# Ternary weights of a gated feed-forward block: rounded and signed in their natural layout, then transposed in bf16

**Trace summary.** How to read it: one execution, slowest core, us unless ns; L and a number is a source line. 1 busy time by engine, 2 the same in 40 slices (tenths; PEclk the granted TensorE clock), 3 DMA queues, 4 the chain that set the end, 5 groups by cost and what they waited for, 6 DMA issues and landing times.

```text
span 151.0 us, 3079 instructions
## 1 busy us (share of the span) xinstructions
PE 119.7 (79%) x995; PEld 62.4 (41%) x999; DVE 112.8 (75%) x282; ACT 92.0 (61%) x173; POOL 93.6 (62%) x168
## 2 busy tenths in 40 slices
PE   4964939459989975974888989797998899999552
PEld 4953728335545623423344423132323344343331
DVE  6986972954759884795998996542798978877881
ACT  3141744937959887486787889878544265335441
POOL 5359986579049367768985367844656875557610
PEclk9999995985589999999999999999999999999999
DMA  5599500000000000000000000000000011110112
GB/s 131 113 382 415 182 4 0 0 0 11 0 2 0 11 0 4 4 0 4 0 8 0 1 10 7 7 0 0 0 0 7 0 35 35 35 37 4 35 35 69
DMA packets 5236, 5.99 MB, mean 40 GB/s; under 512 B 2533, under 2 KB 4709, under 8 KB 4965
## 3 DMA queue, kind: packets, MB, share of 16 engines
q1 hardware_dynamic: 4181, 5.54, 10.8%
q10 hardware_dynamic: 1040, 0.26, 0.8%
HBM read 4.60 MB, written 1.05 MB: 37 GB/s over the span
## 4 chain that ended last, share of the span: by engine, by line
PE 42%; DVE 19%; POOL 17%; issue 10%; ACT 10%; POOLq 0%; DVEq 0%; ACTq 0%
PE ps L1038 7%; PE ps L1059 5%; PE ps L1025 5%; PE ps L1013 4%; PE ps L954 4%; DVE neg_max L674 4%; PE ps L1061 4%; PE ps L1086 3%; PE ps L1001 3%; ACT probs L523 3%; PE ps L1072 2%; POOL q_nat L318 2%; PE ps L1045 2%; DVE hgam L789 2%; ACT w_round L504 2%
## 5 line engine op out<-in xcount | busy, mean ns | idle before, releaser
L674 DVE TENSOR_REDUCE neg_max<-ps 128x8 f32<-128x1024 f32 x32 | 38.6, 1212 | 4.0 <-PE ps L1013 4.0
L523 ACT ACTIVATE probs<-ps 128x512 f32<-128x512 f32 x64 | 34.8, 591 | 6.2 <-PE ps L1025 5.5
L1025 PE MATMUL ps<-q_stack,k_stack 50*128 50x512 bf16 x64 | 17.1, 404 | 4.6 <-ACT probs L523 3.9
L583 ACT ACTIVATE hqT<-ps 128x512 bf16<-128x512 bf16 x16 | 8.7, 594 | 19.2 <-PE ps L1072 19.2
L1059 PE MATMUL ps<-gvT,xqT 128*128 128x512 bf16 x60 | 18.4, 382 | 1.6 <-DVE w_sb L783 1.1
L1013 PE MATMUL ps<-k_stack,q_stack 48*128 48x128 bf16 x256 | 13.7, 226 | 6.1 <-DVE neg_max L674 5.3
L1038 PE MATMUL ps<-probs,v_tiles 128*32 128x512 f32 x128 | 17.9, 632 | 0.3 <-ACT probs L523 0.3
L1013 PEld LDWEIGHTS ps<-k_stack,q_stack 48*128 48x128 bf16 x256 | 8.6, 98 | 18.8 <-issue 17.9
L783 DVE TENSOR_TENSOR w_sb<-gate,ps 128x512 f32<-128x512 f32 x16 | 10.9, 680 | 5.2 <-ACT gate L530 5.2
L398 POOL TENSOR_SCALAR w_sb<-w_sb,hgam 128x1024 f32<-128x1024 f32 x7 | 7.8, 1118 | 10.0 <-DVE hgam L807 10.0
L1001 PE MATMUL ps<-ident_b,q_nat 128*128 128x128 bf16 x128 | 10.1, 243 | 4.9 <-POOL q_nat L318 4.3
(11 more groups left out here) (117 smaller groups left out, 239.9 us busy)
## 6 DMA issues: line engine op xcount, KB each, us to landing
w_sb<-in_L_ffn_gate_w SPq DMA_DIRECT2D x1, 1024.0 KB, 9.1
w_sb<-in_L_ffn_val_w SPq DMA_DIRECT2D x1, 1024.0 KB, 12.1
w_sb<-in_L_ffn_out_w SPq DMA_DIRECT2D x1, 1024.0 KB, 14.1
out<-y SPq DMA_DIRECT2D x8, 128.0 KB, 1.7
x_sb<-in_x SPq DMA_DIRECT2D x1, 512.0 KB, 10.1
ctx_sb<-in_ctx ACTq DMA_DIRECT2D x1, 256.0 KB, 3.8
x_sb<-in_x SPq DMA_DIRECT2D x2, 128.0 KB, 3.2
x_sb<-in_x SPq DMA_DIRECT2D x1, 256.0 KB, 4.0
```

Of the source, the lines that this page charges most:

```text
L523: nc.scalar.activation(probs[:, n % PRING, :], ps[:, 4 + n % 2, :], ACT.Exp, scale=SCALE).then_inc(exp_done, 1)
L674: nc.vector.tensor_reduce(neg_max[:, b % 2, :].rearrange("s (e pg) -> s e pg", e=2)[:, :, p * G:(p + 1) * G], ps[:, at:at + 2, :].rearrang ...
L1025: nc.tensor.matmul(ps[:, 4 + n % 2, :], k_stack[row:row + ROWS, b, p, :], q_stack[row:row + ROWS, b, p * G * S:(p + 1) * G * S], start=Tru ...
```

**Timings so far.**

| what | value |
|---|---|
| time, median of 2 runs | 153.81 us (153.5 to 154.13) |
| the profiled execution's own time | 152.81 us |
| its span | 151.0 us |
| PE, matmuls busy | 119.7 us (79%) |
| DVE busy | 112.8 us (75%) |
| ACT busy | 92.0 us (61%) |
| POOL busy | 93.6 us (62%) |
| mean granted TensorE clock | 0.955 |

**Task.**

```python
def bit_linear(x, w, b):
    gamma_x = jnp.clip(jnp.max(jnp.abs(x), axis=-1, keepdims=True), 1e-05, None)
    scale_x = 127.0 / gamma_x
    x_dq = jnp.clip(jnp.round(x * scale_x), -128.0, 127.0) / scale_x
    ...
    gamma_w = jnp.clip(jnp.mean(jnp.abs(w)), 1e-05, None)
    w_dq = jnp.clip(jnp.round(w / gamma_w), -1.0, 1.0) * gamma_w
    ...
    return jnp.einsum('bsd,hd->bsh', x_ste, w_ste) + b
...
gate = jax.nn.silu(bit_linear(x, gate_w, gate_b))
val = bit_linear(x, val_w, val_b)
return bit_linear(gate * val, out_w, out_b)
...
x = x + jnp.tanh(g_xattn[0]) * _L0_xattn_ref(_layernorm(x, axis=-1), ctx_512, ctx_512)
x = x + jnp.tanh(g_ffn[0]) * _L0_ffn_ref(_layernorm(x, axis=-1), L0_ffn_gate_w, ...)
```

**Change tried.** Each weight matrix is now made ternary where it lies, before any transpose. GpSimd rounds a matrix in place in two halves of 128 x 1024 f32 (times 1/gamma, plus 1.5 * 2^23), at the end of slots 1, 2 and 3. ScalarE takes the sign of the result less that constant, one pass over 128 x 2048 for each matrix, into bf16. TensorE transposes bf16 blocks, eight in a turn; six "w" turns in slots 3 to 5 take the place of the twelve. VectorE copies each turn's 128 x 1024 bf16 out of PSUM into gvT or outT. The turn that follows a "w" turn waits for VectorE's copy, where it waited for ScalarE. The sum over the second matrix moves from slot 1, step 2, to slot 1, step 0, and that over the third from slot 2, step 1, to slot 1, step 2.

```diff
-    WR = 2
+    WR = NB // 2
...
-    WC = 4
+    RH = HID * E // P // 2
     K_BANK = (4, 5, 6, 4)
-    SUM_AT = {(0, 3): 0, (1, 2): 1, (2, 1): 2}
+    SUM_AT = {(0, 3): 0, (1, 0): 1, (1, 2): 2}
+    SIGN_AT = {(2, 3): 0, (3, 2): 1, (4, 2): 2}
+    ROUND_AT = (1, 2, 3)
...
-        w_at = {(1, 3): 0, (1, 5): 1, (1, 6): 2, (1, 7): 3, (2, 3): 4, (2, 4): 5, (2, 6): 6, (3, 0): 7, (3, 4): 8,
-                (3, 6): 9, (4, 4): 10, (4, 6): 11}
-        gamma_at = {(1, 0): 0, (2, 0): 1, (2, 7): 2}
+        w_at = {(3, 5): 0, (3, 7): 1, (4, 5): 2, (4, 7): 3, (5, 4): 4, (5, 6): 5}
+        gamma_at = {(1, 0): 0, (1, 5): 1, (2, 0): 2}
...
-            def ternary(n):
-
-                which, r = n // WU, n % WU * WR
-                pool.wait_ge(w_clipped, n + 1)
-                src = w_clip[:, n % WC, :]
...
-                nc.gpsimd.tensor_scalar(dst, src, 1.0, -MAGIC, ALU.mult, ALU.add).then_inc(w_done, 1)
+            def round_weights(i, half):
+
+                cols = slice(half * RH, (half + 1) * RH)
+                pool.wait_ge(wgam_step, 2 * (i + 1))
+                nc.gpsimd.tensor_scalar(w_sb[i][:, cols], w_sb[i][:, cols], w_gam[:, 2, i:i + 1], MAGIC,
+                                        ALU.mult, ALU.add).then_inc(w_rounded, 1)
...
-                        if i - 2 < len(units):
-                            ternary(units[i - 2])
...
-                for n in units[3:]:
-                    ternary(n)
+                if k in ROUND_AT:
+                    for half in range(2):
+                        round_weights(ROUND_AT.index(k), half)
...
-                elif kind == "w":
-
-                    which = n // WU
-                    act.wait_ge(wgam_step, 2 * (which + 1))
-                    if n >= 2:
-                        act.wait_ge(w_clipped, n - 1)
-                    last = nc.scalar.activation(w_round[:, s, :], misc, ACT.Copy,
-                                                scale=w_gam[:, 2, which:which + 1], bias=MAGIC)
...
+            def sign_weights(i):
+
+                act.wait_ge(w_rounded, 2 * (i + 1))
+                nc.scalar.activation(w_tern[i][:], w_sb[i][:], ACT.Sign, bias=neg_magic[:]).then_inc(w_signed, 1)
...
-            def clip_weights(n):
-
-                dve.wait_ge(misc_free, turn_no[("w", n)] + 1)
-                if n >= WC:
-                    dve.wait_ge(w_done, n - WC + 1)
-                nc.vector.tensor_scalar(w_clip[:, n % WC, :], w_round[:, n % 2, :], MAGIC - 1, MAGIC + 1,
-                                        ALU.max, ALU.min).then_inc(w_clipped, 1)
+            def move_weights(n):
+
+                which, r = n // WU, n % WU * WR
+                dve.wait_ge(misc_full, turn_no[("w", n)] + 1)
...
+                nc.vector.tensor_copy(dst, src).then_inc(w_done, 1)
...
-                    pe.wait_ge(misc_free, turn_no[turn])
+                    pe.wait_ge(misc_free, free_after(turn_no[turn]))
+                    if order[turn_no[turn] - 1][0] == "w":
+                        pe.wait_ge(w_done, order[turn_no[turn] - 1][1] + 1)
...
                     which = n // WU
+                    pe.wait_ge(w_signed, which + 1)
                     for i in range(WR):
...
-                                src = w_sb[which][:, r * E + c * P:r * E + (c + 1) * P]
-                            last = nc.tensor.transpose(misc[:, (i * KC + c) * P:(i * KC + c + 1) * P], src, ident[:])
+                                src = w_tern[which][:, r * E + c * P:r * E + (c + 1) * P]
+                                at = c * WR + i
+                            last = nc.tensor.transpose(misc_b[:, at * P:(at + 1) * P], src, ident_b[:])
```

More of the change, by code:

```diff
@@ L73, in build @@
         neg_half = sb("neg_half", [P, 1])
+        neg_magic = sb("neg_magic", [P, 1])
         x_sb = sb("x_sb", [P, B, E])
@@ L122, in build @@
         s_out = sb("s_out", [P, 1])
-        w_round = sb("w_round", [P, 2, WR * E])
-        w_clip = sb("w_clip", [P, WC, WR * E])
+        w_tern = [sb(f"w{i}_tern", [P, HID * E // P], BF16) for i in range(3)]
         gvT = sb("gvT", [P, 2, KC, NB, P], BF16)
@@ L165, in build @@
         g_done, bo_done = sem("g_done"), sem("bo_done")
-        w_summed, wgam_step, w_clipped, w_done, so_done = sem("w_summed"), sem("wgam_step"), sem("w_clipped"), sem("w_done"), sem("so_done")
+        w_summed, wgam_step, so_done = sem("w_summed"), sem("wgam_step"), sem("so_done")
+        w_rounded, w_signed, w_done = sem("w_rounded"), sem("w_signed"), sem("w_done")
         b_split, b_rows = sem("b_split"), sem("b_rows")
@@ L194, in build, with free_after @@
         turn_no = {t: n for n, t in enumerate(order)}
+        def free_after(n):
+            return sum(t[0] != "w" for t in order[:n])
         fills = [("q", 0, 0)]
@@ L246, in _ @@
                     b = k - 1
-                    sp.wait_ge(misc_free, turn_no[("max", b)] + 1)
+                    sp.wait_ge(misc_free, free_after(turn_no[("max", b)] + 1))
                     for e in range(2):
@@ L252, in _ @@
                 if k == 7:
-                    sp.wait_ge(misc_free, turn_no[("bias", 0)] + 1)
+                    sp.wait_ge(misc_free, free_after(turn_no[("bias", 0)] + 1))
                     row = 0
@@ L271, in _ @@
             nc.gpsimd.memset(neg_half[:], -0.5).then_inc(const_step, 1)
+            nc.gpsimd.memset(neg_magic[:], -MAGIC).then_inc(const_step, 1)
             nc.gpsimd.memset(ones[:], 1.0).then_inc(const_step, 1)
-            pool.wait_ge(const_step, 4)
+            pool.wait_ge(const_step, 5)
             for m in (ident, ident_b):
@@ L441, in _ @@
             for k in range(SLOTS):
-                units = [turn[1] for turn in turns[k] if turn and turn[0] == "w"]
                 group = {1: 3, 3: 4}.get(k)
@@ L550, in _ @@
                     for u in (2 * p, 2 * p + 1):
-                        if turns[k][u]:
+                        if turns[k][u] and turns[k][u][0] != "w":
                             evacuate(turns[k][u])
@@ L560, in _ @@
                         sum_weights(SUM_AT[k, p])
+                    if (k, p) in SIGN_AT:
+                        sign_weights(SIGN_AT[k, p])
                     if UP <= k < UP + B and p % 2 == 0:
@@ L691, in split_max @@
                 ins.then_inc(max_step, 1)
-            def clip_weights(n):
-                dve.wait_ge(misc_free, turn_no[("w", n)] + 1)
-                if n >= WC:
-                    dve.wait_ge(w_done, n - WC + 1)
-                nc.vector.tensor_scalar(w_clip[:, n % WC, :], w_round[:, n % 2, :], MAGIC - 1, MAGIC + 1,
-                                        ALU.max, ALU.min).then_inc(w_clipped, 1)
+            def move_weights(n):
+                which, r = n // WU, n % WU * WR
+                dve.wait_ge(misc_full, turn_no[("w", n)] + 1)
+                if which == 2:
+                    dst = outT[:, r:r + WR, :].rearrange("p r d -> p (r d)")
+                    src = misc_b
+                else:
+                    dst = gvT[:, which, :, r:r + WR, :].rearrange("p c r h -> p c (r h)")
+                    src = misc_b.rearrange("p (c n) -> p c n", c=KC)
+                nc.vector.tensor_copy(dst, src).then_inc(w_done, 1)
             def weight_scale(n):
-                dve.wait_ge(misc_free, turn_no[("gamma", n)] + 1)
+                dve.wait_ge(misc_free, free_after(turn_no[("gamma", n)] + 1))
                 nc.vector.tensor_scalar(w_gam[:, 1, n:n + 1], w_gam[:, 0, n:n + 1], 1e-5, None, ALU.max).then_inc(wgam_step, 1)
@@ L838, in weights_step @@
                     if turn and turn[0] == "w":
-                        clip_weights(turn[1])
+                        move_weights(turn[1])
                     if turn and turn[0] == "gamma":
@@ L950, in turn_of @@
                             if which == 2:
-                                src = w_sb[2][:].rearrange("p (c h r) -> p c r h", c=KC, r=NB)[:, c, r, :]
-                            else:
-                                src = w_sb[which][:, r * E + c * P:r * E + (c + 1) * P]
-                            last = nc.tensor.transpose(misc[:, (i * KC + c) * P:(i * KC + c + 1) * P], src, ident[:])
+                                src = w_tern[2][:].rearrange("p (c h r) -> p c r h", c=KC, r=NB)[:, c, r, :]
+                                at = i * KC + c
+                            else:
+                                src = w_tern[which][:, r * E + c * P:r * E + (c + 1) * P]
+                                at = c * WR + i
+                            last = nc.tensor.transpose(misc_b[:, at * P:(at + 1) * P], src, ident_b[:])
                 elif kind == "xq":
@@ L1053, in up @@
                     pe.wait_ge(b_rows, 48)
-                pe.wait_ge(misc_free, turn_no[("xq", t)] + 1)
+                pe.wait_ge(misc_free, free_after(turn_no[("xq", t)] + 1))
                 bank = 2 * (n % 2) + which
@@ L1079, in down @@
                 if t == 1:
-                    pe.wait_ge(misc_free, len(order))
```

(1 more changed line is left out.)

**After the run.** Slower: a run takes 1.7% more time than it did.

| | median, us | from, to | ratio to the kernel before, 95% interval |
|---|---|---|---|
| before, same session | 153.52 | 151.54 to 154.54 | |
| after | 155.75 | 154.06 to 156.99 | 1.017 (1.0102 to 1.0239) |

The change makes the kernel about 1.7% slower. The ratio leaves out the executions that took over 1.5% longer than the fastest of their kernel, so it is not quite that of the two medians (155.75 / 153.52 = 1.0145). The profiled execution of the kernel after took 154.41 us with a span of 152.6 us (151.0 before) and a mean granted TensorE clock of 0.899 (0.955 before). The kernel before had medians from 151.88 to 155.09 us in the three sets of runs of this study (151.88 us beside the first four experiments, 155.09 us beside the last), so kernels are compared by their ratio to it.

The account below looks back on a forecast made before the run. It took hand-overs in one in-order chain over four engines, 18 to 85 us, as the bound, with no engine full. Terms -10.9 + 2.7 + 2.1 + 1.0, plus 1 us for earlier queries, gave 147.8 us, range 143.5 to 152.0.

Parts of the forecast that it names:

- the f32 transposes, ScalarE's rounding and GpSimd's last step: Chain between 18 and 85 us: 8.9%, 3.7% and 3.6%, together about 10.9 of 67 us, all to go away.
- The prediction's sum: Between 18 and 85 us: -10.9 + 2.7 + 2.1 + 1.0, about 5 us gained, plus 1 us for earlier queries.
- its price for the waits: Second weight turn of each slot waits for the first one's move: three of six VectorE moves counted, 2.1 us.
- 1 us more for earlier queries: A further 1 us gained for the slots that the queries now reach sooner.
- The six turns of transposes: Eight bf16 transposes each, in place of the fp32 ones: an estimated 2.7 us of TensorE added.
- GpSimd's roundings: Six at the ends of slots, an estimated 1.1 us each, waiting for nothing late, so counted off the path.
- its other case: Slots 3 to 5 full on VectorE; moves, waits, ScalarE passes on path, TensorE clock low longer: near 157 us; slower 0.06.
- The three sign passes: ScalarE passes of 1.9 us each, 5.7 us in all; about 1 us should show, since exponentials have some slack.

Follow-up runs that it names:

- the first four experiments: Changed kernel with, in turn: first copy early, 149.07 us; sign passes in quarters, 154.65 us; both of these, 147.23 us; waits filled with unused products, 148.44 us.
- the last: Changed kernel with, in slots 3 to 5, the first copy before the fourth row maximum and the second directly behind it: 144.9 us, ratio 0.942.

**Why the prediction was wrong.**

**The main cause.** The changed kernel is 5.7 us ahead at slot 3, with all its weight turns (eight bf16 transposes each, six in all) still to come, and loses more than that in slots 3 to 5. TensorE there waits for VectorE to copy the weight turns out of the one PSUM bank that all turns share, and its clock falls to half behind two of the three slots' waits. With nothing altered but the place of these copies in VectorE's order (the first ahead of the slot's last row maximum, the second directly behind it), the changed kernel took 144.9 us, 0.942 of the kernel before, where the change as it was made took 155.75 us, 1.017.

**What the prediction had right.** The prediction said that the f32 transposes, ScalarE's rounding and GpSimd's last step, about 10.9 us of the chain, would go, and that GpSimd would no longer stand in its split of the queries. GpSimd's waits for clipped units are gone, and with both copies earlier the kernel ended 5.8% below the kernel before, about 9 us of 153.5. The prediction's sum without its price for the waits is 10.9 - 2.7 - 1.0, and 1 us more for earlier queries, or 8.2 us; that this comes near does not show its terms one by one. The prices of single instructions were right: 1.1 us a rounding, 2.0 us a sign pass, 0.68 us a copy. The six turns of transposes hold 3.7 us of the chain (5.5% of 67 us), where it had 2.7. GpSimd's roundings, which it counted off the path, do not stand on the chain of waits themselves; but beside one of them VectorE's splitting of the maxima took 0.99 us, against 0.18 us in slots 4 and 5 where none runs, and the late second copy of slot 3 stands behind that.

**The term that was mis-sized.** The prediction said: "Of the moves I count three, 2.1 us, because the second turn of each slot must wait for the first one's move, behind a row maximum." A move is VectorE's copy of a turn. It named the right wait and priced it at the copy alone. In the trace TensorE stands 1.75, 1.75 and 1.96 us before these turns, since the row maximum of 1.23 us that VectorE does first cannot begin until TensorE's last scores are there; and it stands 0.95 us before the turn of the biases in slot 4, for the second copy, which the sum did not have. That is 6.4 us and not 2.1.

**The term that was missing.** The sum had nothing for TensorE's clock in slots 3 to 6. The prediction spoke of it only in its other case, as low "for longer in the thinner early slots". From 20 to 40 us the clock was a little lower (0.70 and 0.61 in the two stretches of 10 us, against 0.83 and 0.63), and these slots still came out 5.7 us ahead. What cost time was the half clock behind the waits, from about 51 to 59 us and again at 76 to 78 us. With the waits kept and filled on TensorE with products of no use, the clock stayed at 1.00 from 40 to 80 us, the time from the copy of the queries in slot 3 to that in slot 6 was 31.36 and not 35.64 us, 4.3 us less, and the kernel took 148.44 us, 0.973 of the kernel before (1.8 us of its lead stood before slot 3, where the two kernels are alike). With both copies earlier, and so without the waits as well, the same stretch took 8.9 us less: about half of the loss is the clock (4.3 us), and about half, by difference, the standing itself (8.9 - 4.3 = 4.6 us). The Trainium skill, "TensorE: Matmul & The Clock Gate", section "HAM oscillation — how this bites in real kernels", tells of a kernel that drops to the lower clock in each of its waits for DMA and starts its next stretch slow. The trace agrees on the slow start, with 1.86 us for value products that take 1.00 us before the wait, but not on each wait: behind the second, of 1.75 us, the clock stayed at 1.00.

**The other case.** The prediction gave 157 us for slots "full on VectorE", with moves and sign passes on the path. The measured time is near that, and the waits for the moves, which this case named too, are what came; but VectorE is not full. From the copy of the queries in slot 3 to that in slot 6 it is busy 26.32 of 35.64 us (74%), where before it was 23.07 of 28.83 us (80%). Only with both copies earlier does it come near, at 25.42 of 26.70 us (95%). The three sign passes, which the prediction priced at about 1 us together, are not what lost the gain: with all three whole and in their places, the two earlier copies alone brought the kernel to 0.942. Cut into quarters, with the copies as in the changed kernel, they left it at 1.0124 of the kernel before, not to be told from the 1.017 with whole passes.

**What to carry to other kernels.**

When a buffer passes from one engine's hands to another's, price the wait by where the new reader stands in its own order: here a copy of 0.68 us cost 1.75 us because a 1.23 us reduction that depends on the waiting engine stood before it. A wait of TensorE has a second price, the clock behind it, and filling the wait with products of no use tells the two prices apart in one run. Before a change is given up, look where in the run it loses, and count which work it has only put off when it is ahead: this one lost 6.8 us in slots 3 to 5, and two changes of order made it 5.8% faster than the kernel before.

**What the hardware showed that was not expected.**

The clock fell without any long stop of TensorE: from 46 to 52 us its longest idle time was 1.75 us, it was busy 1.07, 1.16 and 1.08 us in the three stretches of 2 us, and the granted clock went from 1.00 to 0.50 (from 2.4 to 1.2 GHz). From 60 to 64 us, around a wait of the same 1.75 us, it was busy 0.75 and 1.16 us, and the clock stayed at 1.00. So the length of the wait does not settle it, and what does is shown by no run here.

Some of VectorE's small instructions got longer beside GpSimd. The splitting of the maxima, 128 x 32, took 0.99 us at 49.23 us in the changed kernel, while GpSimd's rounding ran (47.97 to 50.19 us); the median of the eight is 0.195 us, and in slots 4 and 5, where GpSimd rounds nothing, it took 0.18 us. With only the first copy ahead of the row maximum, the conversion before it took 1.00 us, against a median of 0.18 us of its eight, and the splitting 1.07 us, each ending with one of the two roundings:

```profile
48.23 1.00 DVE L687 CAST max_parts<-neg_max 128x32 bf16<-128x32 f32 x1
49.26 1.07 DVE L690 TENSOR_TENSOR max_parts<-neg_max,max_parts 128x32 bf16<-128x32 f32 x1
50.25 0.68 DVE L703 COPY gvT<-ps 128x1024 bf16<-128x1024 bf16 x1
```

```profile
48.04 2.25 POOL L417 TENSOR_SCALAR w_sb<-w_sb,w_gam 128x1024 f32<-128x1024 f32 x2
```

That is why the second copy came only at 50.25 us there, and why the bias turn waited 1.90 us. In the changed kernel the same delay, 0.8 us, stands before the second copy at 50.15 us and the bias turn's wait of 0.95 us. The Trainium skill, "SBUF — State Buffer", section "Who interferes with whom", says that a VectorE instruction with two SBUF inputs, or a cast in one of its fast modes, is blocked for the whole length of a GpSimd instruction that holds the port they share; the trace agrees, at 1.00 and 1.07 us against 0.18 and 0.19 us, though no row shows in which mode the cast ran. One small subtraction at 48.11 us, just as the rounding began, was not held (0.17 us).
